# A head's first score tile as one FP32 product of 128 columns

**Trace summary.** How to read it: one execution, slowest core, us unless ns; L and a number is a source line. 1 busy time by engine, 2 the same in 40 slices (tenths; PEclk the granted TensorE clock), 3 DMA queues, 4 the chain that set the end, 5 groups by cost and what they waited for, 6 DMA issues and landing times.

```text
span 1023.7 us, 26318 instructions
## 1 busy us (share of the span) xinstructions
PE 970.3 (95%) x9207; PEld 871.2 (85%) x9207; DVE 887.7 (87%) x2298; ACT 774.4 (76%) x2071; POOL 594.2 (58%) x761
## 2 busy tenths in 40 slices
PE   5999999987999999999999999999999999999985
PEld 4888888875798999899889888998998998888874
DVE  6978787756799999999998999999899999999983
ACT  3454444424898888898888898888888988988881
POOL 3323242213787588658676875787497668665320
PEclk9999999998999999999999999999999999999996
DMA  9685747311568867866787678668867976767894
GB/s 313 192 249 157 230 152 221 109 47 46 83 113 168 148 104 135 177 130 112 150 159 138 125 138 171 113 130 172 137 108 129 185 137 125 137 125 125 148 151 100
DMA packets 405170, 148.12 MB, mean 145 GB/s; under 512 B 347312, under 2 KB 398896, under 8 KB 405040
## 3 DMA queue, kind: packets, MB, share of 16 engines
q1 hardware_dynamic: 404128, 146.06, 68.7%
q10 hardware_dynamic: 912, 0.39, 0.1%
HBM read 45.75 MB, written 16.78 MB: 61 GB/s over the span
## 4 chain that ended last, share of the span: by engine, by line
PE 62%; DVE 7%; ACT 4%; issue 2%; POOL 1%; DMA 1%; SPq 0%; POOLq 0%; DVEq 0%
PE bank L1063 32%; PE bank L1095 13%; PE bank L1149 9%; PE bank L1101 5%; DVE split L1049 4%; PE bank L1105 2%; DVE probs L1021 2%; ACT probs L962 2%; ACT split L971 1%; DMA turned<-split 1%; ACT q_tok L945 0%; PE bank L1081 0%; POOL q_tok L798 0%; PE bank L1083 0%; POOL q_turn L792 0%
## 5 line engine op out<-in xcount | busy, mean ns | idle before, releaser
L962 ACT ACTIVATE probs<-probs,neg_max 128x128 f32<-128x128 f32 (+3 forms) x512 | 290.9, 568 | 42.3 <-DVE neg_max L1021 39.7
L1021 DVE CUSTOM_DVE_ANT_0 probs<-bank,mask 128x128 f32<-128x128 f32 (+3 forms) x512 | 248.4, 486 | 51.1 <-PE bank L1063 41.3
L1049 DVE SCALAR_TENSOR_TENSOR split<-probs,split 128x768 f16<-128x768 f32 (+1 forms) x256 | 274.2, 1071 | 0.5 <-ACT split L971 0.5
L1063 PE MATMUL bank<-keyt_h,qt_h 128*128 128x256 f32 (+2 forms) x512 | 193.8, 379 | 15.9 <-DVE neg_max L1021 14.9
L792 POOL TENSOR_TENSOR q_turn<-q_tok,cos 128x256 f32<-128x256 f32 x124 | 119.7, 965 | 151.0 <-ACT q_tok L945 135.3
L971 ACT ACTIVATE split<-probs 128x768 f16<-128x768 f32 (+1 forms) x256 | 189.1, 739 | 0.0
L1063 PE MATMUL bank<-keyt_h,qt_l 128*128 128x256 f32 (+2 forms) x512 | 166.5, 325 | 0.0
L1063 PE MATMUL bank<-keyt_l,qt_h 128*128 128x256 f32 (+2 forms) x512 | 165.7, 324 | 0.0
L1149 PE MATMUL bank<-lat,turned 128*128 128x64 f16 x3840 | 135.7, 194 | 4.6 <-issue 4.5
L1149 PEld LDWEIGHTS bank<-lat,turned 128*128 128x128 f16 x3840 | 120.6, 98 | 11.3 <-issue 5.4
L798 POOL TENSOR_TENSOR q_tok<-q_turn 128x256 f32<-128x256 f32 x124 | 120.7, 974 | 9.7
(11 more groups left out here) (128 smaller groups left out, 2427.8 us busy)
## 6 DMA issues: line engine op xcount, KB each, us to landing
w_in<-in_L_ffn_w SPq DMA_DIRECT2D x16, 1024.0 KB, 7.3
xs<-xt_scratch SPq DMA_DIRECT2D x16, 512.0 KB, 5.3
x_in<-in_L_attn_hidden_states SPq DMA_DIRECT2D x8, 512.0 KB, 5.1
xt_scratch<-xt_h SPq DMA_DIRECT2D x8, 512.0 KB, 5.5
xt_scratch<-xt_l SPq DMA_DIRECT2D x8, 512.0 KB, 6.8
z_scratch<-z SPq DMA_DIRECT2D x16, 256.0 KB, 3.9
turned<-split SPq DMA_TRANSPOSE x256, 3.5
gate<-z_scratch SPq DMA_DIRECT2D x8, 512.0 KB, 4.6
```

Source lines behind the costliest of these rows:

```text
L962: act.activation(span, span, ACT.Exp, scale=-1.0, bias=neg_max[:, t:t + 1], accum_out=sums[:, h % 2, t:t + 1]).then_inc(s_probs, 1)
L1021: dve.tensor_tensor_reduce(out=probs[:, h % 2, home(t)], in0=score_bank[s % 2][:, 0:N], in1=mask[:, SEQ - N:SEQ], scale=-SCALE, scalar=-NE ...
L1049: dve.scalar_tensor_tensor(split[:, h % 2, 1, cols], probs[:, h % 2, cols], P_SCALE, split[:, h % 2, 0, cols], ALU.mult, ALU.subtract).the ...
L1063: ins = pe.matmul(ps, a, w, start=(first and i == 0), stop=(last and i == 2))
```

**Timings so far.**

| what | value |
|---|---|
| time, median of 3 runs | 1026.79 us (1026.68 to 1027.99) |
| profiled execution: its time, its span | 1025.53 us, 1023.7 us |
| TensorE products / weight loads, busy | 970.3 us (95%) / 871.2 us (85%) |
| VectorE, ScalarE, GpSimd, busy | 887.7 (87%), 774.4 (76%), 594.2 us (58%) |
| chain that ended last | PE 62%, DVE 7%, ACT 4%, issue 2% |
| line 992, subtraction that makes `qt_l`, 512 columns | 128 times, mean 686 ns |
| line 948, copy that makes `qt_h`, 512 columns | 128 times |

**Reference program.**

```python
q_rope = q_rope * cos + rotate_half(q_rope) * sin
k_rope = k_rope * cos + rotate_half(k_rope) * sin
q_full = jnp.concatenate([q_nope, q_rope], axis=-1)
k_full = jnp.concatenate([k_nope, k_rope], axis=-1)
scores = jnp.einsum('bhqd,bhkd->bhqk', q_full, k_full) * SCALING
scores = jnp.where(causal, scores, jnp.finfo(scores.dtype).min)
attn = jax.nn.softmax(scores.astype(jnp.float32), axis=-1).astype(v.dtype)
out = jnp.einsum('bhqk,bhkd->bhqd', attn, v)
```

**Modification.** The first tile's queries and the first 128 keys of a sequence are also kept whole in FP32 (`qt_f`, `keyt_f`), and the first tile's scores are one FP32 product of 128 columns in place of three FP32R products of 256. The split queries `qt_h` and `qt_l` lose the first tile's 128 columns: ScalarE copies 128 columns and 384 columns in two instructions instead of 512 in one, and VectorE's subtraction goes over 384. The first tile's keys are copied once more for each sequence. The other three tiles' products stay.

```diff
--- before.py
+++ after.py
@@ -672,11 +672,14 @@
     qlt_l = sb("qlt_l", [P, SEQ], FP32R)
     keyt_h = sb("keyt_h", [P, 2, SEQ], FP32R)
     keyt_l = sb("keyt_l", [P, 2, SEQ], FP32R)
+
+    keyt_f = sb("keyt_f", [P, 2, P])
     lat = sb("lat", [P, 2 * TILES, 2, KV_LORA], FP16)
     q_tok = sb("q_tok", [P, 2, TILES, GH, HW])
     q_turn = sb("q_turn", [P, 2, GH, ROPE])
-    qt_h = sb("qt_h", [P, 2, GH, SEQ], FP32R)
-    qt_l = sb("qt_l", [P, 2, GH, SEQ], FP32R)
+    qt_f = sb("qt_f", [P, 2, GH, P])
+    qt_h = sb("qt_h", [P, 2, GH, SEQ - P], FP32R)
+    qt_l = sb("qt_l", [P, 2, GH, SEQ - P], FP32R)
     neg_max = sb("neg_max", [P, 4])
 
     probs = sb("probs", [P, 2, SPAN * P])
@@ -939,13 +942,16 @@
                 elif kind == "flip":
                     cols = slice(at * P, (at + 1) * P)
                     act.copy(qlt_h[:, :, cols], ps[:, 0:2 * P].rearrange("p (a c) -> p a c", a=2))
+                    if at == 0:
+                        act.copy(keyt_f[:, b % 2, :], ps[:, 2 * P:3 * P])
                     ins = act.copy(keyt_h[:, b % 2, cols], ps[:, 2 * P:3 * P])
                 elif kind == "query":
                     g, t = at
                     ins = act.copy(q_tok[:, g % 2, t, :, :], ps[:, :].rearrange("p (h f) -> p h f", h=GH))
                 elif kind == "queryT":
                     g, j = at
-                    ins = act.copy(qt_h[:, g % 2, j, :], ps[:, :])
+                    act.copy(qt_f[:, g % 2, j, :], ps[:, 0:P])
+                    ins = act.copy(qt_h[:, g % 2, j, :], ps[:, P:])
                 else:
                     ins = act.copy(mt_h[:, at % 2, :], ps[:, :])
                 ins.then_inc(s_work_hi, 1)
@@ -989,7 +995,7 @@
                                             fp(keyt_h[:, b % 2, cols]), ALU.subtract)
                 elif kind == "queryT":
                     g, j = at
-                    ins = dve.tensor_tensor(qt_l[:, g % 2, j, :], ps[:, :], fp(qt_h[:, g % 2, j, :]), ALU.subtract)
+                    ins = dve.tensor_tensor(qt_l[:, g % 2, j, :], ps[:, P:], fp(qt_h[:, g % 2, j, :]), ALU.subtract)
                 else:
                     ins = dve.tensor_tensor(mt_l[:, at % 2, :], ps[:, :], fp(mt_h[:, at % 2, :]), ALU.subtract)
                 ins.then_inc(s_work_free, 1)
@@ -1119,10 +1125,15 @@
                     if t == 0:
                         pe.wait_ge(*left(number["queryT", b, (g, j)]))
                     pe.wait_ge(s_scores_free, s + 1)
-                    N = max(keys_of(t), 2 * P)
-                    rows = slice(t * P, (t + 1) * P)
-                    three(score_bank[s % 2][:, 0:N], qt_h[:, g % 2, j, rows], qt_l[:, g % 2, j, rows],
-                          keyt_h[:, b % 2, 0:N], keyt_l[:, b % 2, 0:N], True, True).then_inc(s_scores, 1)
+                    N = keys_of(t)
+                    rows = slice((t - 1) * P, t * P)
+                    if t == 0:
+                        ins = pe.matmul(score_bank[s % 2][:, 0:P], qt_f[:, g % 2, j, :], keyt_f[:, b % 2, :],
+                                        start=True, stop=True)
+                    else:
+                        ins = three(score_bank[s % 2][:, 0:N], qt_h[:, g % 2, j, rows], qt_l[:, g % 2, j, rows],
+                                    keyt_h[:, b % 2, 0:N], keyt_l[:, b % 2, 0:N], True, True)
+                    ins.then_inc(s_scores, 1)
                 n = project_at(s)
                 if n is not None:
                     b, j = n
```

**Predicted.** The prediction took TensorE as the bound: 0.44 us of products replaced by 0.27 us frees 0.17 us a head, 22 us over 128 heads, of which about 60%, 13 us, was counted on, giving 1014 us, range 1002 to 1028.

**After the run.** New time over old: 0.987, so faster.

The changed kernel takes 1013.75 us (median of 4 runs, 1013.04 to 1015.58) against 1027.32 us for the kernel before beside it: 13.6 us less, a ratio of 0.987 with the interval [0.9853, 0.9887].

The account below looks back on a forecast made before the run.

Parts of the forecast that it names:

- What bounds the kernel: Middle stretch: TensorE bounds it, busy 99.35 of 101 us, with VectorE at 95.04 and ScalarE at 89.56 close behind.
- VectorE's saving: Split of the queries: subtraction loses a quarter of its columns, up to 0.17 of 686 ns; work falls to about 5.4 us.
- The price of the FP32 product: First tile on TensorE: estimated 0.27 us, against 0.44 us for the three products removed; frees 0.17 us a head.
- The transpose that served as the lower bound: TensorE: a 128-column FP32 transpose, 0.09 us (four in 0.36 us), taken as the floor for the FP32 product's price.
- The share that is kept: Whole kernel: about 60% of TensorE's freed 22 us was expected to shorten the time, 13 us.
- ScalarE's second copy: Split of the queries: a second copy adds a fixed part near 0.16 us; ScalarE's work rises to 5.3 us a head.
- The way to the other side: First tile: FP32 weight reloads stall FP32R work, 0.50 us instead of 0.44, and exponentials are delayed; 1035 us; slower 0.17.
- the prediction's estimate from that: First tile's FP32 product: four passes, as 512 columns at the 256-column rows' pace, 0.24 us; 26 us saved in all.

**Why the time came out as predicted, and which terms were off.**

The change made the kernel 13.6 us faster, 1013.75 us against 1027.32 us, ratio 0.987 [0.9853, 0.9887]. The cause is two savings at once: TensorE spends 0.14 us less on each head's first tile (18 us over 128 heads), and VectorE is busy for about 0.21 us less a head (26.7 us in all), 0.13 us of it in the shorter subtraction. With the FP32 product alone the kernel took 1020.44 us, with the shorter subtraction alone 1022.68 us, with both and no other part of the change 1014.23 us. The forecast was 1014 us; that it came so close is in part luck, since a saving counted too high and a share counted too low cancel.

- **What bounds the kernel: right, but not the whole of it.** The prediction had TensorE as the bound, and a middle stretch after the change still has it busy for 98.78 of 101 us. It treated VectorE's saving only as room for TensorE's. That step was wrong: the shorter subtraction by itself gave 4.3 us (ratio 0.9958 [0.9941, 0.9974]) with TensorE's work unchanged, and without it the FP32 product kept 6.6 us of its 18. The two engines hand two score banks to and fro. With the FP32 product alone, the distances to the first products of the second and third tiles, where TensorE waits for a bank, grew by 9.9 us (41.9 to 51.8 us); the shorter subtraction alone took 2.0 us off them.
- **The price of the FP32 product: near, with two terms too large.** The prediction took 0.27 us, between a transpose and the products that go, and so 0.17 us saved. Counted from the transposes to the second product behind the tile, 0.92 us became 0.78 us: 0.14 us saved. The product itself takes 0.22 us, two parts of 0.11 us. The three products that went took 0.36 us and not the 0.44 us that was counted: the first FP32R product behind transposes is recorded as starting 0.08 us early, and the weight loads go through the same place 0.11 to 0.12 us apart. The transpose that served as the lower bound, 0.09 us, was too short for the same reason; transposes start 0.11 us apart.
- **The share that is kept: too low, and not a share of one saving.** 60% of 22 us was counted on; 13.6 us came, 75% of TensorE's 18, but 4.3 us came with VectorE's saving alone. The two misses cancel. What was lost stands in the heads whose first tile is followed by the transposes of a mixed pair (two heads' result), which VectorE must then split too, in 0.69 us: there the distances to the next tiles' first products grew from 23.5 to 31.6 us, about as much as the product saves in them. In the heads with the output projection behind the first tile they fell from 16.4 to 14.5 us. With the shorter subtraction everywhere and the product in the heads with the projection alone the kernel took 1013.93 us, with it in the others alone 1018.16 us, with it in none 1022.68 us. So in half of the heads the product adds nothing that shows once the other half has it. These runs leave out the low part of the queries that three products need; with it VectorE would have to subtract all 512 columns in those heads, which no run measured.
- **ScalarE's second copy: too large, and free in effect.** It was put at 0.16 us a head. The two copies overlap by 0.12 us and take 0.07 us more than the one (0.66 in place of 0.59 us). Without the second copy the kernel took 1014.23 us, so it costs nothing that shows.
- **The way to the other side did not come.** It had the FP32 product stall the FP32R work behind it and cost 0.50 us. It takes 0.22 us, and the loads behind it follow 0.11 us apart.

By the Trainium skill, "FP8 and Floating Point Precision", section "TensorE Precision Notes", true FP32 goes through the array four times, and the prediction's estimate from that was 0.24 us. The trace has 0.22 us, which agrees in size; it records two products and two weight loads, and 0.11 us is also the distance at which weight loads follow one another elsewhere, so no run here shows four passes.

What stays open: how much of VectorE's part is the subtraction itself and how much the splits that became shorter with it, which no run separates; how the surplus of the two parts together over their sum (12.8 against 6.6 + 4.3 us) comes about, or whether it is noise, and why the heads with a mixed pair shortened by 2.3 us when only they had the FP32 product.

**What to carry to other kernels.**

Where two engines hand buffers to and fro and both are busy for most of the time (99.35 and 95.04 of 101 us here), a saving on one can be worth a third of itself (6.6 of 18 us here) until the other is relieved too: look for a change that takes work from both, and put the rest on the engine whose extra work shows no effect. Count a removed instruction by the distance between neighbours that stay: a single record that starts early (by 0.08 us here) looks like a cost and is none. Two records on one engine can overlap, so an added instruction is counted from first start to last end, not by the sum of the durations. A tile that is too narrow for cheap products of high and low parts can be cheaper as one product of full precision: at 128 columns two parts of 0.11 us here took the place of three padded products of 0.12 us, while halving the columns of the three saved next to nothing (1.1 us).

**What was unexpected of the hardware.**

**A narrow FP32R product costs what its weight load costs.** In a row, products of 128 columns started 0.11 us apart and products of 256 columns 0.12 us; halving the columns of the first tile's three brought 1.1 us in all. Which of the two sets the pace, the load or the product, no run separates. By the Trainium skill, "TensorE: Matmul & The Clock Gate", section "LDWEIGHTS (loading the stationary operand)", a load takes its columns divided by 1.2, in ns: 107 ns for 128. The FP32 and FP32R loads of the traces follow one another at 0.11 us, which agrees; the FP16 loads of 128 columns in the product with the latent values follow at 0.03 us, so it does not hold for those.

**Shortening one VectorE operation shortened another.** With the subtraction cut, in the whole change or by itself, the 768-column split fell from 1069 ns to 988 or 987 ns; with the FP32 product alone it stayed at 1062 ns. One place where such a split is stretched, timelines of VectorE and of GpSimd, kernel after:

```profile
608.66 2.63 DVE L1055 SCALAR_TENSOR_TENSOR split<-probs,split 128x512 f16<-128x512 f32 x1
```

```profile
608.36 2.38 POOL L920 TENSOR_TENSOR gate<-aside,gate 128x1024 f32<-128x1024 f32 x1
```

The split lasts 2.63 us where its mean is 1.09 us, and ends 0.55 us after GpSimd's operation ends (611.29 against 610.74). By the Trainium skill, "SBUF — State Buffer", section "Who interferes with whom", a VectorE instruction with two inputs in SBUF and a GpSimd instruction that reads SBUF exclude one another for a whole instruction; this row agrees with it. So do the others: in the kernel before and the kernel after, every split that took over 0.1 us longer than the shortest began while a GpSimd operation was running. Of those of 768 columns (0.95 us undisturbed), all 39 end 0.81 or 0.82 us after the end of a GpSimd operation; of those of 512 columns (0.65 us undisturbed), all but two of 149 end 0.54 or 0.55 us after one. Stretched 768-column splits number 29 of 128 in the kernel before, with the FP32 product alone and with the three unpadded products, and 9 or 10 in every run with the shorter subtraction. The shorter split is therefore fewer meetings with GpSimd's operations; why the shorter subtraction moves the splits out of their way was not tested, since no run moved GpSimd's work by itself.
